# Merging three parts of a GpSimd block and moving a normalisation and a key spread in a pipelined two-layer attention kernel

## The chip, the cores and the metric

The kernel runs on one core of a Trainium2 chip. The core has five engines that run their own instruction streams side by side and wait for each other on semaphores: TensorE (PE in the profile; PEld is its weight load), VectorE (DVE), ScalarE (ACT), GpSimd (POOL) and SyncE (SP, which only starts transfers here). The metric is the device time of one execution, in microseconds (us). Lower is better.

## The reference

Sixteen batches of x (128 rows of 128) pass through four sublayers, each added to x behind a gate `tanh(g)`. Cut to what matters here:

```python
x = x + tanh(g_xattn[0]) * L0_xattn(ctx, layernorm(x), ...)   # 16 heads of 64; keys: 77 context rows + 128 own rows
x = x + tanh(g_ffn[0])   * L0_ffn(layernorm(x), ...)          # 128 -> 512, gelu, 512 -> 128, butterfly weights
x = x + tanh(g_xattn[1]) * L1_xattn(layernorm(x), ctx, ...)   # 16 heads of 8, top 32 of 77 keys, softmax
x = x + tanh(g_ffn[1])   * L1_ffn(layernorm(x), ...)          # router: each row goes to 1 of 8 experts
# layernorm(x) = (x - mean) / sqrt(var + 1e-5)
```

The change touches how three of these layer norms are worked out in time: `(x - mean) * (var + eps) ** -0.5`, where VectorE makes mean and variance, GpSimd the power, and VectorE the normalised rows.

## The kernel before

The sublayers are run as a software pipeline over the batches. `run_steps` (L243) calls each engine's `step` 21 times, i = 0 to 20: steps 0 to 5 and 16 to 20 are written out, steps 6 to 15 are a hardware loop. In step i the batches in flight are P = i, A = i-1, A2 = i-2, B = i-3, C = i-4 and E = i-5, each where it exists (0 to 15). P is staged, A and A2 are in the first attention, A2 then goes into the feed-forward, B leaves it and starts the second attention, C and E finish that and the router. A step has 8 slots, 0 to 7, and each engine's list of work for a slot is written out by hand; nothing is reordered afterwards, so what stands first on an engine runs first.

Per step, what matters here:

- VectorE: `maxima` (L1477, tile `negmax`) in every slot, for the first softmax; `top_32` (L1516) in every slot, four rounds of MAX8 and MATCH_REPLACE8 for two heads (L1531, L1537), with a callback `between` after two of the four rounds; in slot 0 `residual` and `statistics` of B (tiles `b_st`, `b_mv`), in slot 3 those of A2 (`f_st`, `f_mv`), then those of E (`c_st`, `c_mv`). `statistics` releases GpSimd's `rsqrt`; `normal` (L1502) waits for what `rsqrt` makes and writes `b_z`, `f_z` or `r_z`. Before the change `normal` of B and of A2 stand in `between`.
- GpSimd: `rsqrt` (L501: L504, then the power, L506); `normalise` (L494, L498) of the first softmax's four groups of heads; `below_max` (L514, L517) and `keep_top` (L520, L524) of the second softmax, whose exponentials ScalarE makes in between; `spread_keys` (L508, L510), the block-diagonal keys `kbd` of the second attention (printed as `wT`), needed in slot 4; `add_rows`, `copy_keys`, `stage_inputs`.
- ScalarE: everything goes through L1188; the tile tells what it is: `prob` is the first softmax's exponentials (`exps`), `raw` the second attention's scores and exponentials, `p1T` its transposed probabilities, `kvT` the keys of the next batch, which free bank M.
- TensorE: `second_scores` (L923) waits for `p1T` to be read out of bank X; `down` (L903) waits for `kvT` to be read out of bank M; `context_T` (L726 on `c_z`) waits for `b_q`.

The layer norms of the inputs need a reciprocal root for all 16 batches: `roots` (L442), on GpSimd, nine dependent instructions, each waiting for the one before. It is called for batch 0 ahead of the steps, for batches 1 to 3 in step 0, and for the 12 others in three parts: part 0 in step 2 slot 6, part 1 in step 3 slot 2, part 2 in step 3 slot 6. The first use of its result is `stage_inputs` in step 4 slot 4. Behind part 2 stand, in slot 7 of step 3, `below_max` of batch 0 and `normalise` of batch 2. ScalarE's list there is: second scores out, second exponentials of batch 0 (which wait for that `below_max`), then `keys_out` (`kvT`).

Steps 17 to 20 have no A, so TensorE has little to do and `top_32` is the bulk of the work. Behind step 20 the expert tiles are run.

Of the kernel before, what the change touches and what calls it, by code (L numbers as in the profile page):

```python
# [24 lines left out]
def flamingo_kernel(nc, t, out):  # L25
# [25 lines left out]
    with ExitStack() as ctx:  # L51
# [353 lines left out]
        def _(pool):  # L405
# [33 lines left out]
                ins.then_inc(s["rs_step"], 1)  # L439
                pool.wait_ge(s["rs_step"], count[0])  # L440

            def roots(b0, b1, parts=(0, 1, 2)):  # L442

                var_x, var_c = ln_x[:, b0:b1, 1], ln_c[:, b0:b1, 1]
                rx, rx2, rc, exponent = (a[:, b0:b1] for a in (rs_x, rs_x2, rs_c, half))
                if 0 in parts:
                    pool.wait_ge(s["st_x"], 2 if b1 == 1 else 2 * NB)
                    then(g.tensor_scalar(rx, var_x, EPS, 1.0, ALU.add, ALU.mult))
                    then(g.tensor_tensor(rx, rx, exponent, ALU.pow))
                if 1 in parts:  # L450
                    then(g.tensor_tensor(rx2, rx, rx, ALU.mult))
                    then(g.tensor_tensor(rx2, rx2, var_x, ALU.mult))
                    then(g.tensor_scalar(rx2, rx2, EPS, 1.0, ALU.add, ALU.mult))
                    then(g.tensor_tensor(rx2, rx2, exponent, ALU.pow))
                    then(g.tensor_tensor(rx, rx, rx2, ALU.mult))
                if 2 in parts:
                    pool.wait_ge(s["st_c"], 2 if b1 == 1 else 2 * NB)
                    then(g.tensor_scalar(rc, var_c, EPS, 1.0, ALU.add, ALU.mult))
                    then(g.tensor_tensor(rc, rc, exponent[0:NK, :], ALU.pow))

            roots(0, 1)
            pool.wait_ge(s["ld_gain"], 64)
# [170 lines left out]
            def step(i, at):  # L633
                P, A, A2, B, C, E = (at(n) for n in range(6))
                for slot in range(SLOTS):
                    if i == 16 and slot == 0:
                        sort_constants()
                    if (i, slot) == (0, 7):
                        coefficients()
                    if (i, slot) == (2, 2):  # L640
                        biases()
                    if (i, slot) in UP_AT:
                        up_part(UP_AT[i, slot])
                    if (i, slot) in DOWN_AT:
                        down_part(DOWN_AT[i, slot])
                    if slot == 0:
                        if C is not None:
                            keep_top(C, 0)
                        if B is not None:
                            rsqrt(B, b_mv, b_rs, "b_stats", "b_eps", "brs_ready")  # L650
                    if slot == 1:
                        if B is not None:
                            if i == 3:
                                pool.wait_ge(s["c_bo"], 1)
                            add_rows(B, bo, "bz_ready", "xo_added")
                        if C is not None:
                            below_max(C, 1)
                        if A is not None:
                            normalise(A, 0)
                    if slot == 2:  # L660
                        if C is not None:
                            keep_top(C, 1)
                        if A is not None:
                            copy_keys(A)
                        if B is not None:
                            spread_keys(B)
                    if slot == 3:
                        if C is not None:
                            below_max(C, 2)
                        if A2 is not None:  # L670
                            rsqrt(A2, f_mv, f_rs, "f_stats", "f_eps", "frs_ready")
                        if E is not None:
                            rsqrt(E, c_mv, c_rs, "c_stats", "c_eps", "crs_ready")
                        if A is not None:
                            normalise(A, 1)
                    if slot == 4:
                        if A2 is not None:
                            if i == 2:
                                pool.wait_ge(s["c_ffnb"], 2)
                            add_rows(A2, ffn_bias, "fz_ready", "xb_added")  # L680
                        if C is not None:
                            keep_top(C, 2)
                        if P is not None:
                            stage_inputs(P)
                    if (i, slot) == (0, 4):
                        roots(1, 4)
                    if (i, slot) in ((2, 6), (3, 2), (3, 6)):
                        roots(4, NB, {(2, 6): (0,), (3, 2): (1,), (3, 6): (2,)}[i, slot])
                    if slot == 5:
                        if C is not None:  # L690
                            below_max(C, 3)
                        if A is not None:
                            normalise(A, 2)
                        if E is not None:
                            keep_input(E)
                    if slot == 6 and C is not None:
                        keep_top(C, 3)
                    if slot == 7:
                        if B is not None:
                            below_max(B, 0)  # L700
                        if A is not None:
                            normalise(A, 3)
                    for b in PLACE_AT.get((i, slot), ()):
                        place_row(b)
# [693 lines left out]
        def _(dve):  # L1398
# [213 lines left out]
            def step(i, at):  # L1612
                P, A, A2, B, C, E = (at(n) for n in range(6))
                for slot in range(SLOTS):
# [14 lines left out]
                    if slot == 0 and B is not None:  # L1629
                        reach(dve, "y_psum", B, 1)  # L1630
                        reach(dve, "xb_added", B, 1)
                        residual(B, batch(xs, B), M[:, 0:D], 2, "x2_ready")
                        statistics(B, batch(xs, B), b_st, b_mv, "x2_ready", "b_stats")
                    if slot == 3 and A2 is not None:
                        reach(dve, "o_psum", A2, QUADS)
                        residual(A2, batch(xs, A2), OA[:, 0:D], 0, "x1_ready")
                        statistics(A2, batch(xs, A2), f_st, f_mv, "x1_ready", "f_stats")
                    if slot == 7 and E is not None:
                        if i == 5:
                            dve.wait_ge(s["ld_router"], 32)  # L1640
# [17 lines left out]
                        inverses(A, 1)  # L1658

                    def between():  # L1660
                        if slot == 0 and B is not None:
                            normal(B, batch(xs, B), b_z, b_mv, b_rs, "brs_ready", "bz_ready")
                        if slot == 3 and A2 is not None:
                            normal(A2, batch(xs, A2), f_z, f_mv, f_rs, "frs_ready", "fz_ready")
                        if slot in (1, 5, 7) and A is not None:
                            inverses(A, slot // 2)

# [56 lines left out]
```

## Time and profile before

| | |
|---|---|
| runs | 796.77, 798.46, 798.1 us; median 798.1, mean 797.8 |
| the profiled execution | 796.77 us, of which its span is 795.0 us and 1.8 us lie around it |
| PE busy | 717.2 us, 90% of the span |
| DVE busy | 574.9 us, 72% |
| ACT busy | 463.9 us, 58% |
| POOL busy | 452.4 us, 57% |
| mean granted TensorE clock | 0.927 of 2.4 GHz |

The busy shares are averages over stages that differ. From 218 to 598 us the ten steps of the loop repeat every 37.9 us. From about 640 to 722 us steps 17 to 20 run, then the expert tiles until 795. In the chain of work that ended last PE has 44% of the span and DVE 30%.

### The profile page before, as it was taken

The numbers are of one execution on the slowest core, as the hardware profiler recorded it, in microseconds if no ns is written. First come the engines' busy times: TensorE is split into PE (matmuls) and PEld (weight loads), VectorE is DVE, ScalarE is ACT, GpSimd is POOL, SyncE is SP. The second block draws the span as 40 slices with busy tenths as digits, with TensorE's granted clock in tenths as the row PEclk, the third lists the DMA queues.
The fourth block names the chain that finished last, engine by engine and source line by source line (L and its number), as shares of the span: only waits on it lengthen the run. The fifth ranks groups of instructions, "written<-read, shape, count | busy, mean of one in ns | idle before, by whom it ended". The sixth has DMA issues, their size and how long they took to land.

```text
span 795.0 us, 17992 instructions
## 1 busy us (share of the span) xinstructions
PE 717.2 (90%) x4442; PEld 575.6 (72%) x4442; DVE 574.9 (72%) x3758; ACT 463.9 (58%) x1226; POOL 452.4 (57%) x705
## 2 busy tenths in 40 slices
PE   5899989999999999999999999999999965752896
PEld 5766677778787877777787787777877854541886
DVE  2755525788887979797888887879788899964222
ACT  2265567686767676767677676768576734220221
POOL 6275747665665747474847565656566445642243
PEclk9689999999999999999999999999999985555799
DMA  6200099930000000000000000000000000101772
GB/s 196 63 1 1 1 292 304 298 113 1 2 2 0 0 0 0 0 0 0 0 0 0 0 0 0 0 0 0 0 1 2 2 0 15 47 15 53 209 219 67
DMA packets 38531, 37.85 MB, mean 48 GB/s; under 512 B 3632, under 2 KB 34247, under 8 KB 38482
## 3 DMA queue, kind: packets, MB, share of 16 engines
q1 hardware_dynamic: 32984, 27.76, 12.7%
q10 hardware_dynamic: 3994, 6.36, 2.8%
q0 software_dynamic: 1504, 3.17, 1.1%
q8 instruction: 20, 0.33, 0.2%
q14 instruction: 29, 0.24, 0.1%
HBM read 16.28 MB, written 21.45 MB: 47 GB/s over the span
## 4 chain that ended last, share of the span: by engine, by line
PE 44%; DVE 30%; ACT 11%; issue 7%; SPq 3%; POOL 2%; DMA 2%; another core or an unknown queue 1%; DVEq 1%; ACTq 0%; POOLq 0%
DVE raw L1537 12%; DVE m L1531 9%; PE bank L854 8%; PE bank L726 6%; PE bank L881 4%; PE bank L842 4%; ACT prob L1188 4%; DVE negmax L1479 3%; PE bank L1160 3%; PE bank L871 3%; PE bank L1170 3%; PE bank L872 2%; ACT raw L1188 2%; PE bank L903 2%; PE bank L940 2%
## 5 line engine op out<-in xcount | busy, mean ns | idle before, releaser
L1537 DVE MATCH_REPLACE8 raw<-m,raw 128x77 f32<-128x77 f32 x1024 | 220.1, 222 | 0.0
L1531 DVE MAX8 m<-raw 128x8 f32<-128x77 f32 x1024 | 189.3, 226 | 1.1 <-DVE raw L1537 0.6
L1188 ACT ACTIVATE prob<-bank,negmax 128x205 f32<-128x205 f32 x256 | 108.3, 428 | 99.0 <-DVE negmax L1479 98.7
L498 POOL TENSOR_TENSOR prob<-prob,inv 128x820 f32<-128x820 f32 x64 | 99.4, 1553 | 64.4 <-DVE inv L1484 64.4
L1479 DVE TENSOR_REDUCE negmax<-bank 128x2 f32<-128x410 f32 x128 | 74.2, 580 | 80.9 <-PE bank L854 79.0
L517 POOL TENSOR_TENSOR raw<-raw,m 128x616 f32<-128x616 f32 x64 | 77.8, 1216 | 93.3 <-DVEq L1513 93.3
L854 PE MATMUL bank<-kvT,g_sb 128*128 128x205 f32 x512 | 123.8, 365 | 0.0
L854 PEld LDWEIGHTS bank<-kvT,g_sb 128*128 128x128 f32 x512 | 83.0, 190 | 10.2
L940 PEld LDWEIGHTS bank<-v,p1T 77*128 77x128 f32 x512 | 73.4, 213 | 14.7 <-issue 4.5
L1537 DVE MATCH_VALUE_LOAD raw<-m,raw 128x8 f32 x1024 | 78.0, 76 | 0.0
L940 PE MATMUL bank<-v,p1T 77*128 (+1 forms) x512 | 70.6, 265 | 8.2 <-ACT p1T L1188 3.9
L842 PE MATMUL bank<-kvT,a_w 128*128 128x128 f32 x512 | 69.2, 279 | 1.1 <-ACT z_sb L1188 0.7
L871 PE MATMUL bank<-ptc,kv_ctx 77*128 77x512 f32 x128 | 67.0, 605 | 3.2 <-issue 2.8
L881 PE MATMUL bank<-b_w,z_sb 128*128 128x128 f32 x512 | 69.7, 280 | 0.0
L726 PE MATMUL bank<-ident,prob 128*77 128x128 f32 (+1 forms) x512 | 66.9, 274 | 0.0
L881 PEld LDWEIGHTS bank<-b_w,z_sb 128*128 128x128 f32 x512 | 64.5, 194 | 2.4 <-issue 0.5
L872 PE MATMUL bank<-ptl,kv_lat 128*128 128x512 f32 x128 | 65.5, 592 | 0.0
L842 PEld LDWEIGHTS bank<-kvT,a_w 128*128 128x128 f32 x512 | 63.2, 194 | 2.1 <-ACT z_sb L1188 1.5
L1188 ACT ACTIVATE g_sb<-bank 128x512 f32<-128x512 f32 x64 | 38.3, 599 | 35.8 <-PE bank L842 35.8
L726 PEld LDWEIGHTS bank<-ident,prob 128*77 128x77 f32 (+1 forms) x512 | 58.1, 145 | 0.9 <-issue 0.5
L726 PE MATMUL bank<-ident,raw 128*77 128x128 f32 (+1 forms) x280 | 48.8, 306 | 10.4 <-DMA raw<-in_L_xattn_Wq 5.6
L1188 ACT ACTIVATE p1T<-bank 77x512 f32<-77x512 f32 x64 | 38.0, 594 | 31.1 <-PE bank L726 31.1
(232 smaller groups left out, 1337.7 us busy)
## 6 DMA issues: line engine op xcount, KB each, us to landing
z_sorted<-no_row SPq DMA_DIRECT2D x1, 17415.0 KB, 64.8
b_w<-in_L_ffn_W ACTq DMA_DIRECT2D x23, 256.0 KB
z_tile<-z_sorted SPq DMA_DIRECT2D x23, 129.0 KB, 2.6
w<-in_L_ffn_W SPq DMA_DIRECT2D x8, 256.0 KB, 4.6
raw<-in_L_xattn_Wkv SPq DMA_DIRECT2D x2, 512.0 KB, 5.7
xs<-in_x SPq DMA_DIRECT2D x1, 960.0 KB, 6.9
cx<-in_ctx SPq DMA_DIRECT2D x1, 577.5 KB
raw<-in_L_xattn_Wq SPq DMA_DIRECT2D x1, 512.0 KB, 3.7
```

The lines of the kernel that those rows point to most:

```text
L498: g.tensor_tensor(p, p, inv[:, 4 * q:4 * q + 4].unsqueeze(2).to_broadcast([128, 4, KV]), ALU.mult).then_inc(s["p_norm"], 1)
L726: return nc.tensor.transpose(dst, src, ident[0:rows, 0:rows])
L842: last = mm(GZ[:, 128 * n:128 * n + 128], a_w[:, 4 * q + n, :], kvT[:, NK:KV], start=True, stop=True)
L854: last = mm(dst[:, n, :], g_sb[:, (p // 2) % 2, 2 * (p % 2) + n, :], kvT[:, :], start=False, stop=(n == 1), skip_group_check=True)
L871: mm(GZ[:, :], kv_ctx[:, :], ptc[:, :, :].rearrange("p h q -> p (h q)"), start=True, stop=False)
L872: mm(GZ[:, :], kv_lat[:, :], ptl[:, :, :].rearrange("p h q -> p (h q)"), start=False, stop=True)\
L881: last = mm(OA[:, 0:D], z_sb[:, n, :], b_w[:, 4 * q + n, :], start=(q == 0 and n == 0), stop=(q == QUADS - 1 and n == 3))
L940: last = mm(M[:, c:c + D1 + 1], p1T[:, n, :], v1[:, bass.ds(b, 1), 4 * q + n, :].squeeze(1), start=True, stop=True)
L1188: return nc.scalar.activation(dst, src, f, **kw)
L1479: v.tensor_reduce(negmax[:, 2 * p:2 * p + 2], s_bank[p % 2][:, 0:2 * KV].rearrange("p (h n) -> p h n", h=2), AX_X, ALU.max, negate=True).t ...
L1531: v.max(m8[:, h, r, :], sw[:, h, src, :]).then_inc(s[name], 1)
L1537: v.match_replace(sw[:, h, 1, :], m8[:, h, r, :], sw[:, h, src, :], TAKEN)\
```

## The change

Four edits, all of order; no instruction is added or taken away.

1. VectorE: `normal` of B (slot 0) and of A2 (slot 3) no longer stand in `between`, half way through `top_32`, but right behind `statistics`, ahead of the slot's `maxima`.
2. GpSimd: `spread_keys` moves from slot 2 to slot 0, behind `rsqrt` of B.
3. GpSimd: `roots(4, NB)` is no longer in three parts; all nine instructions stand in step 3 slot 6.
4. In `roots`, the two instructions for the context come ahead of the last two for x.

```diff
-                if 0 in parts:
-                    pool.wait_ge(s["st_x"], 2 if b1 == 1 else 2 * NB)
...
+                then(g.tensor_scalar(rx2, rx2, EPS, 1.0, ALU.add, ALU.mult))
+                pool.wait_ge(s["st_c"], 2 if b1 == 1 else 2 * NB)
+                then(g.tensor_scalar(rc, var_c, EPS, 1.0, ALU.add, ALU.mult))
+                then(g.tensor_tensor(rc, rc, exponent[0:NK, :], ALU.pow))
+                then(g.tensor_tensor(rx2, rx2, exponent, ALU.pow))
+                then(g.tensor_tensor(rx, rx, rx2, ALU.mult))
...
                         if B is not None:
                             rsqrt(B, b_mv, b_rs, "b_stats", "b_eps", "brs_ready")
+                            spread_keys(B)
...
                         if A is not None:
                             copy_keys(A)
-                        if B is not None:
-                            spread_keys(B)
...
-                    if (i, slot) in ((2, 6), (3, 2), (3, 6)):
-                        roots(4, NB, {(2, 6): (0,), (3, 2): (1,), (3, 6): (2,)}[i, slot])
+                    if (i, slot) == (3, 6):
+                        roots(4, NB)
...
                         statistics(B, batch(xs, B), b_st, b_mv, "x2_ready", "b_stats")
+                        normal(B, batch(xs, B), b_z, b_mv, b_rs, "brs_ready", "bz_ready")
...
                         statistics(A2, batch(xs, A2), f_st, f_mv, "x1_ready", "f_stats")
+                        normal(A2, batch(xs, A2), f_z, f_mv, f_rs, "frs_ready", "fz_ready")
...
                     def between():
-                        if slot == 0 and B is not None:
-                            normal(B, batch(xs, B), b_z, b_mv, b_rs, "brs_ready", "bz_ready")
-                        if slot == 3 and A2 is not None:
-                            normal(A2, batch(xs, A2), f_z, f_mv, f_rs, "frs_ready", "fz_ready")
                         if slot in (1, 5, 7) and A is not None:
```

VectorE's list in slot 3 of a step, before. The rows with `negmax` are the maxima of two heads, `c_mv` belongs to batch E, `raw` and `m` to `top_32`; in brackets the semaphores that a row waits for.

```order
L1500 BN_AGGR f_mv<-f_st 128x2 [waits f_stats]
L1479 TENSOR_REDUCE negmax<-bank 128x2 [waits s_psum]
L1491 SCALAR_TENSOR_TENSOR rows_out<-bank,tg,xs 128x128 [waits xo_added,o1_psum]
L1497 BN_STATS c_st<-rows_out 128x6 [waits x3_ready]
L1500 BN_AGGR c_mv<-c_st 128x2 [waits c_stats]
L1484 RECIPROCAL inv<-rowsum 128x4 [waits exp_done]
L1531 MAX m<-raw 128x8 [waits sc_ready]
L1531 MAX m<-raw 128x8
L1537 MATCH_REPLACE raw<-m,raw 128x77 [waits topk_even] x2
L1531 MAX m<-raw 128x8 [waits topk_even] x2
L1537 MATCH_REPLACE raw<-m,raw 128x77 [waits topk_even] x2
L1504 TENSOR_SCALAR f_z<-xs,f_mv,f_rs 128x128 [waits frs_ready]
```

The same place with the change (its file is four lines shorter from here on):

```order
L1496 BN_AGGR f_mv<-f_st 128x2 [waits f_stats]
L1500 TENSOR_SCALAR f_z<-xs,f_mv,f_rs 128x128 [waits frs_ready]
L1475 TENSOR_REDUCE negmax<-bank 128x2 [waits s_psum]
L1487 SCALAR_TENSOR_TENSOR rows_out<-bank,tg,xs 128x128 [waits xo_added,o1_psum]
L1493 BN_STATS c_st<-rows_out 128x6 [waits x3_ready]
L1496 BN_AGGR c_mv<-c_st 128x2 [waits c_stats]
L1480 RECIPROCAL inv<-rowsum 128x4 [waits exp_done]
```

`f_z` has moved ahead of ten other rows, and its wait for GpSimd's power now directly follows the statistics that release it. In slot 0 `b_z` moves in the same way ahead of `negmax`.

GpSimd's list at the end of step 3 and the start of step 4, before: behind the `normalise` of slot 5 (`prob`), the last part of `roots`, then `below_max`, `normalise` and `keep_top`.

```order
L498 TENSOR_TENSOR prob<-prob,inv 128x820 [waits inv_ready,exp_done]
L458 TENSOR_SCALAR rs_c<-ln_c 77x12 [waits st_c]
L459 TENSOR_TENSOR rs_c<-rs_c,half 77x12 [waits rs_step]
L517 TENSOR_TENSOR raw<-raw,m 128x616 [waits topk_done,rs_step]
L498 TENSOR_TENSOR prob<-prob,inv 128x820 [waits inv_ready,exp_done]
L524 TENSOR_TENSOR raw<-raw 128x308 [waits e_done]
```

And with the change:

```order
L495 TENSOR_TENSOR prob<-prob,inv 128x820 [waits inv_ready,exp_done]
L447 TENSOR_SCALAR rs_x<-ln_x 128x12 [waits st_x]
L448 TENSOR_TENSOR rs_x<-rs_x,half 128x12 [waits rs_step]
L449 TENSOR_TENSOR rs_x<-rs_x 128x12 [waits rs_step]
L450 TENSOR_TENSOR rs_x<-rs_x,ln_x 128x12 [waits rs_step]
L451 TENSOR_SCALAR rs_x<-rs_x 128x12 [waits rs_step]
L453 TENSOR_SCALAR rs_c<-ln_c 77x12 [waits st_c,rs_step]
L454 TENSOR_TENSOR rs_c<-rs_c,half 77x12 [waits rs_step]
L455 TENSOR_TENSOR rs_x<-rs_x,half 128x12 [waits rs_step]
L456 TENSOR_TENSOR rs_x<-rs_x 128x12 [waits rs_step]
L514 TENSOR_TENSOR raw<-raw,m 128x616 [waits topk_done,rs_step]
```

Seven instructions more stand ahead of the `below_max` (`raw<-raw,m`) of batch 0.

## Rows read from the trace of the kernel before

**Rows 1.** Windows: busy time of each engine in three stretches, in us.

```profile
core 0: us, PE busy (x) PEld busy (x) DVE busy (x) ACT busy (x) POOL busy (x), PEclk, DMA share, GB/s
218.00:256.00 38.00, 37.38 (x240) 29.96 (x238) 31.77 (x219) 26.70 (x72) 23.00 (x34) 1.00 0.00 1
641.00:648.00 7.00, 6.17 (x26) 5.29 (x25) 6.42 (x51) 1.53 (x4) 4.35 (x4) 0.51 0.00 0
640.00:680.00 40.00, 27.16 (x127) 21.71 (x127) 37.35 (x287) 14.71 (x30) 22.57 (x27) 0.64 0.03 11
```

**Rows 2.** Waits of TensorE, 218 to 598 us: waiter, releaser, sum in us, times, longest.

```profile
PEld bank L923 <- ACT p1T L1188: 3.5, 10, 0.3
PE bank L903 <- ACT kvT L1188: 3.1, 10, 0.3
...
PE bank L726 <- ACT b_q L1188: 2.4, 10, 0.2
```

**Rows 3.** Timeline, VectorE, slot 0: start, us, line, operation, [idle before it <- releaser].

```profile
331.06 0.18 DVE L1500 BATCH_NORM_AGGREGATE b_mv<-b_st 128x2 f32<-128x6 f32 x1
333.26 0.58 DVE L1479 TENSOR_REDUCE negmax<-bank 128x2 f32<-128x410 f32 x1 [2.03 <-PE bank L854]
...
335.15 0.34 DVE L1504 TENSOR_SCALAR b_z<-xs,b_mv,b_rs 128x128 f32 x1
335.41 0.38 DVE L1531 MAX8 m<-raw 128x8 f32<-128x77 f32 x2
```

**Rows 4.** Timeline of GpSimd in the same slot 0: the power of `rsqrt`.

```profile
331.71 0.55 POOL L506 TENSOR_TENSOR b_rs<-b_rs,half 128x1 f32<-128x1 f32 x1
```

**Rows 5.** Timeline of VectorE, slot 3 of the same step.

```profile
345.34 0.18 DVE L1500 BATCH_NORM_AGGREGATE f_mv<-f_st 128x2 f32<-128x6 f32 x1
345.94 0.58 DVE L1479 TENSOR_REDUCE negmax<-bank 128x2 f32<-128x410 f32 x1 [0.42 <-PE bank L854]
...
349.14 1.04 DVE L1504 TENSOR_SCALAR f_z<-xs,f_mv,f_rs 128x128 f32 x1
350.10 0.37 DVE L1531 MAX8 m<-raw 128x8 f32<-128x77 f32 x2
```

**Rows 6.** Timeline of ScalarE in slot 3: second probabilities out.

```profile
347.39 0.58 ACT L1188 ACTIVATE p1T<-bank 77x512 f32<-77x512 f32 x1
```

**Rows 7.** Timeline of TensorE behind it, in slot 4.

```profile
348.96 0.68 PE L923 MATMUL bank<-wT,b_q 128*128 128x308 f32 x2
```

**Rows 8.** Timeline of GpSimd, steps 2 and 3: `roots(4, NB)` in three parts.

```profile
100.36 2.29 POOL L449 TENSOR_TENSOR rs_x<-rs_x,half 128x12 f32<-128x12 f32 x1
...
121.11 0.21 POOL L451 TENSOR_TENSOR rs_x<-rs_x 128x12 f32<-128x12 f32 x1
...
124.34 0.21 POOL L455 TENSOR_TENSOR rs_x<-rs_x 128x12 f32<-128x12 f32 x1
...
135.03 0.20 POOL L458 TENSOR_SCALAR rs_c<-ln_c 77x12 f32<-77x12 f32 x1
135.31 2.28 POOL L459 TENSOR_TENSOR rs_c<-rs_c,half 77x12 f32<-77x12 f32 x1
138.99 1.22 POOL L517 TENSOR_TENSOR raw<-raw,m 128x616 f32<-128x616 f32 x1 [1.40 <-DVEq L1513]
```

**Rows 9.** Timeline of ScalarE, end of step 3.

```profile
140.71 0.73 ACT L1188 ACTIVATE raw<-raw 128x616 f32<-128x616 f32 x1
```

**Rows 10.** Timeline of TensorE, start of step 4.

```profile
141.72 1.16 PE L903 MATMUL bank<-wd,f_h 128*128 128x128 f32 x8
```

**Rows 11.** Timeline of TensorE, step 17: idle time before it in brackets.

```profile
640.81 0.33 PE L726 MATMUL bank<-ident,b_z 128*128 128x128 f32 x1 [3.05 <-DVE c_z L1548]
```

**Rows 12.** Timeline of VectorE, step 20: a wait for `rsqrt` with no cover.

```profile
721.12 0.35 DVE L1504 TENSOR_SCALAR r_z<-rows_out,c_mv,c_rs 128x128 f32<-128x128 f32 x1 [1.14 <-POOL c_rs L506]
```

**Rows 13.** Timeline of GpSimd, step 16, slot 0.

```profile
598.32 0.56 POOL L506 TENSOR_TENSOR b_rs<-b_rs,half 128x1 f32<-128x1 f32 x1
```

**Rows 14.** Timeline of VectorE, step 16, slot 0.

```profile
598.34 0.58 DVE L1479 TENSOR_REDUCE negmax<-bank 128x2 f32<-128x410 f32 x1 [2.17 <-PE bank L854]
```

More of the change, by code:

```diff
@@ L440, in then, with roots @@
                 pool.wait_ge(s["rs_step"], count[0])
-            def roots(b0, b1, parts=(0, 1, 2)):
+            def roots(b0, b1):
                 var_x, var_c = ln_x[:, b0:b1, 1], ln_c[:, b0:b1, 1]
                 rx, rx2, rc, exponent = (a[:, b0:b1] for a in (rs_x, rs_x2, rs_c, half))
-                if 0 in parts:
-                    pool.wait_ge(s["st_x"], 2 if b1 == 1 else 2 * NB)
[L448 to L459, printed above, removed]
+                pool.wait_ge(s["st_x"], 2 if b1 == 1 else 2 * NB)
+                then(g.tensor_scalar(rx, var_x, EPS, 1.0, ALU.add, ALU.mult))
+                then(g.tensor_tensor(rx, rx, exponent, ALU.pow))
+                then(g.tensor_tensor(rx2, rx, rx, ALU.mult))
+                then(g.tensor_tensor(rx2, rx2, var_x, ALU.mult))
+                then(g.tensor_scalar(rx2, rx2, EPS, 1.0, ALU.add, ALU.mult))
[4 more added lines that the diff above has]
+                then(g.tensor_tensor(rx, rx, rx2, ALU.mult))
             roots(0, 1)
```

## The prediction, made before the changed kernel was run

> **What bounds the kernel now.** First the windows, for each stage. In the loop TensorE works 37.38 us of every 38 at a granted clock of 1.00, VectorE 31.77 [rows 1]: TensorE is the bound, and a step can gain no more than the 0.62 us it is not at work. In steps 17 and 18 it is the other way round: VectorE works 37.35 of 40 us, TensorE 27.16 [rows 1]. Then the waits, for what holds TensorE up in the loop. Over ten steps it waits 3.1 us for `kvT` and 2.4 us for `b_q`, and its weight load 3.5 us for `p1T` [rows 2]: 0.3, 0.24 and 0.35 us a step. The first hangs on TensorE's own scores and is not touched. The other two are ends of chains through VectorE and ScalarE: slots 0 to 2 (`negmax`, exponentials, `b_q`), slots 3 and 4 (`negmax`, exponentials, `p1T`). Last the timelines, for what stands around the moved instructions.
>
> **The loop, slot 0 (gain).** `b_mv` starts at 331.06, GpSimd's power starts at 331.71 and ends at 332.26 [rows 3, 4]. VectorE then does nothing until the scores for `negmax` arrive, after 2.03 us idle, at 333.26 [rows 3]. So `b_z`, put ahead of `negmax`, runs at about 332.3 to 332.7, inside a wait that is there anyway, and costs nothing. From its old place it goes: 335.15 to 335.41 is 0.26 us [rows 3]. Everything on VectorE from there to slot 3 comes 0.26 us earlier against TensorE, and with it `b_q`. What hides it is TensorE's lateness; with the cover gone it costs a whole round trip to GpSimd (below).
>
> **The loop, slot 3 (about even).** Here the cover is short: `negmax` waited 0.42 us, starting at 345.94 [rows 5]. An `f_z` that follows `f_mv` must wait for GpSimd. The only such wait seen with nothing in it is that of `r_z` in step 20, 1.14 us idle [rows 12]; in slot 0 the power ends 1.20 us after `b_mv` starts [rows 3, 4], which agrees. With `f_mv` starting at 345.34 [rows 5], `f_z` starts at about 346.6 and `negmax` 0.26 later, at 346.9: 0.95 us late. Queued behind it are E's residual and statistics, `inv` and `top_32`. In exchange `f_z` leaves the middle of `top_32`: 349.14 to 350.10 is 0.96 us [rows 5]. It takes that long there and not `b_z`'s 0.34 [rows 3]; in the old place GpSimd's `prob` multiply runs at the same time, in the new one GpSimd waits for `c_mv`. I take 0.34 for the new place, 1.04 as the other end. So the `negmax` of slot 4 comes 0.96 - 0.95, or 0.0 us, earlier by this, and 0.26 by slot 0: 0.26 to 0.29, say 0.29 with the small pauses between instructions. One thing could spoil it: ScalarE's `p1T` of slot 3 also comes 0.95 late, at 348.34 for 347.39, and ends at 348.92 [rows 6]; `second_scores` reads the bank it empties and starts at 348.96 [rows 7]. All of it shifted by slot 0's 0.26, and TensorE by its 0.24: it just fits. The Trainium skill (SBUF — State Buffer, section "SBUF: two separate sides") says that VectorE and GpSimd share one pair of ports, which an instruction holds whole while the other waits. By that the place next to an idle GpSimd gives the short `f_z`, and the sum stays as it is; if the length went with the tile, it would be rival 2's.
>
> **Steps 4 to 15.** 0.29 us for each of steps 5 to 15 is -3.2 us; step 4 has no batch E and only part of the chain, -0.2 us. The bounds are 0 and 0.62 a step.
>
> **Spread keys, and the order inside `roots`: nothing.** The spread moves into GpSimd's wait for `b_z`, and `negmax` or `below_max` wait for nothing on it; its reader is slot 4. With the two root instructions for the context ahead of two for x, the same nine run before anything reads them.
>
> **Step 16 (loss).** Here GpSimd first makes the constants of the sort, and its power for `b_rs` runs at 598.32 to 598.88 [rows 13], while `negmax` starts at 598.34 [rows 14]. With `b_z` ahead, `negmax` starts at about 598.95 + 0.26 = 599.2: 0.87 late, less the 0.26 taken out: +0.6 us.
>
> **Steps 17 and 18 (loss).** No `negmax` is left to wait for, VectorE is the bound, and each moved `normal` exposes the round trip that half a `top_32` covered: slot 0 and slot 3 of step 17, slot 0 of step 18. Three times 1.1 us (1.14 by [rows 12], less a pause that was there) is +3.3 us. The bounds are 2.5 and 3.5.
>
> **The nine roots in one block (loss).** The three parts took 0.28 + 2.29 + 0.08 = 2.65 us, 121.11 to 124.55 and a pause, 3.5, and 135.03 to 137.59, 2.6 [rows 8]. The first two stood where GpSimd had time; what they free gains nothing, as TensorE is saturated in steps 2 and 3. Together, starting at 135.03, they end at 143.8. `below_max` of batch 0, which ran at 138.99 [rows 8], starts there, and 1.22 us later, at 145.08, the second exponentials, which ran at 140.71 [rows 9]: 4.4 us late. Behind these on ScalarE stands `kvT`, behind `kvT` on TensorE `down`, at 141.72 [rows 10]. TensorE stops for 4.4 us, and as it has no spare time in the steps that follow, all of it stays: +4.4 us. From both sides: 4.0 and 4.7.
>
> **TensorE's clock behind that stop (loss).** After an idle 3.05 us [rows 11] the granted clock was 0.51 for the 7 us from 641 to 648, that is 1.2 GHz for nearly all of it [rows 1]. A stop of 4.4 us is longer, and it stands where TensorE is saturated, so half of the slow stretch is lost: 3.5 us if all of it is filled with work, 0 if the clock stays up. I take 3.0, near the row, since part may fall into the stop. The Trainium skill (TensorE: Matmul & The Clock Gate, section "Why this matters for your kernels") warns against long gaps between bursts of matmuls because the clock falls back. By it the sum holds; without it, it would be 3 us less.
>
> **The sum.** -3.2 - 0.2 + 0.6 + 3.3 + 4.4 + 3.0 = +7.9 us. The profiled execution, 796.8 us with 1.8 outside its span, becomes 804.7. It was the fastest of the three; their mean is 797.8, so I forecast 805.7 us.
>
> **Rivals.**
> 1. The clock stays at 2.4 GHz through the stop: 802.7. For: one stop, with a busy TensorE on both sides. Against: the same was so in step 17. 0.18.
> 2. Slot 3 does not come out even: `f_z` stays at 1.04 us, `negmax` is 1.65 late and `p1T` with it, and TensorE waits some 0.5 us more a step instead of 0.29 less. 11 x 0.8 = 8.8 more: 814.5. Against: GpSimd has nothing to do at that moment. 0.08.
> 3. Faster. The loop's period is set by the chain and not by TensorE's work (its busy time may hide waits, since ends of matmuls are modelled), so that both 0.26 and 0.96 come back in each step while the slot 3 wait hides. 11 x 1.2 = 13.2 for 3.2: 795.7. It decides from 1.0 us a step on, where it pays the losses. Against: the 0.62 us of [rows 1]. 0.05.
> 4. The block does not stop TensorE, since `below_max` or the exponentials have cover I don't see; then neither stop nor clock: 7.4 less, 798.3. Against: the row of [rows 9] followed its releaser at once, and `down` followed `kvT`. 0.07.
>
> **Chances.** My forecast has 0.62, within 803.5 to 808.5. Differences within 0.2% (1.6 us) can't be told from none; slower by more: forecast and rivals 1 and 2, 0.88; the same: rival 4, 0.07; faster: rival 3, 0.05. The range takes in the forecast and rival 1 with their bounds, 800.8 to 809.5.
>
> **What would show it.** In the timeline of TensorE an idle of about 4.4 us ahead of `down` in step 4, and the granted clock at 0.50 for some us behind it; GpSimd's nine roots in a row up to about 143.8. In the loop a period of 37.6 us for 37.9, `f_z` at 0.34 us right behind its power, the `negmax` behind it starting 0.9 us late, TensorE's waits for `b_q` gone. In steps 17 and 18 three idles of 1.1 us on VectorE ahead of `b_z`, `f_z`, `b_z`. I am wrong if the loop's step changes by more than 0.3 us either way from 37.6, or if TensorE doesn't stop.

## The result, and the profile after

| | before | after |
|---|---|---|
| runs, us | 796.77, 797.78, 798.1, 798.46 | 823.84, 824.0, 827.6, 827.65 |
| median | 797.9 | 825.8 |
| profiled execution (span) | 796.77 (795.0) | 824.25 (822.5) |

The ratio is 1.035, 95% interval 1.032 to 1.039: 27.9 us slower. The forecast was 7.9 us more, 805.7, in a range of 800.8 to 809.5. The direction was right and the size 3.5 times too small.

To place the 28 us I read the start of `b_mv` (once a step, VectorE's timeline) in every trace. The columns are traces: before, after, and four of the experiments below. What lies outside the steps differs too: the changed kernel reaches `b_mv` of step 3 2.6 us later (112.74 for 110.18) and needs 3.5 us less behind step 20, so that the steps' 28.5 us are 27.5 in the spans.

| step, `b_mv` to `b_mv`, us | before | after | a_spread2 | b_normals | b_roots | b_loop |
|---|---|---|---|---|---|---|
| 3 | 33.73 | 40.12 | 39.64 | 37.12 | 38.73 | 34.06 |
| 4 | 35.56 | 37.63 | 37.60 | 36.23 | 36.45 | 35.53 |
| 5 | 37.97 | 38.51 | 37.54 | 37.53 | 37.96 | 37.54 |
| 6 to 15, each | 37.86 | 38.76 | 37.53 | 37.54 | 37.84 | 37.53 |
| 16 | 37.28 | 40.49 | 37.75 | 37.73 | 37.26 | 37.26 |
| 17 | 33.39 | 37.54 | 35.63 | 35.63 | 33.39 | 33.39 |
| 18, to `c_mv` | 10.78 | 13.82 | 11.89 | 11.89 | 10.78 | 10.78 |
| sum | 567.3 | 595.7 | 575.3 | 571.5 | 573.0 | 563.9 |

The loop did not go from 37.9 to 37.6, it went to 38.8. VectorE's timeline in slot 0 of step 9, the place of [rows 3]:

```profile
345.33 0.18 DVE L1496 BATCH_NORM_AGGREGATE b_mv<-b_st 128x2 f32<-128x6 f32 x1
346.58 2.27 DVE L1500 TENSOR_SCALAR b_z<-xs,b_mv,b_rs 128x128 f32 x1 [1.06 <-POOL b_rs L503]
348.76 0.57 DVE L1475 TENSOR_REDUCE negmax<-bank 128x2 f32<-128x410 f32 x1
349.26 0.37 DVE L1527 MAX8 m<-raw 128x8 f32<-128x77 f32 x2
```

GpSimd's beside it, the place of [rows 4]:

```profile
345.71 0.19 POOL L501 TENSOR_SCALAR b_rs<-b_mv 128x1 f32<-128x1 f32 x1 [1.02 <-DVE b_mv L1496]
345.99 0.55 POOL L503 TENSOR_TENSOR b_rs<-b_rs,half 128x1 f32<-128x1 f32 x1
346.50 2.26 POOL L507 TENSOR_TENSOR wT<-k1T,head_mask 128x1232 f32<-128x1232 f32 x1
```

`b_z` takes 2.27 us for the 0.34 of [rows 3]. It begins 0.08 us after the spread (printed as `wT`) and ends 0.09 us after it. `b_z` takes 2.25 to 2.28 us in all 16 steps that have a B. The power that releases `b_z` is the instruction right ahead of the spread, so the two always start together. Slot 3 went as forecast, VectorE and, from ScalarE's timeline, `p1T` ([rows 5, 6]):

```profile
360.57 0.18 DVE L1496 BATCH_NORM_AGGREGATE f_mv<-f_st 128x2 f32<-128x6 f32 x1
361.81 0.35 DVE L1500 TENSOR_SCALAR f_z<-xs,f_mv,f_rs 128x128 f32 x1 [1.06 <-POOL f_rs L503]
362.07 0.58 DVE L1475 TENSOR_REDUCE negmax<-bank 128x2 f32<-128x410 f32 x1
```

```profile
363.52 0.58 ACT L1184 ACTIVATE p1T<-bank 77x512 f32<-77x512 f32 x1
```

TensorE's waits from 218 to 598 us, from the waits of all engines (us in total, times, longest), beside [rows 2]:

```profile
PE bank L722 <- ACT b_q L1184: 6.3, 10, 0.6
...
PE bank L899 <- ACT kvT L1184: 3.0, 10, 0.3
...
PE bank L867 <- ACT g_sb L1184: 2.8, 10, 0.3
```

The wait for `b_q`, which was to go from 2.4 us to nothing, went to 6.3, and one for `g_sb` is new with 2.8. Windows of one loop step and of the place behind the stop ([rows 1]):

```profile
229.00:267.00 38.00, 36.76 (x232) 29.02 (x231) 32.34 (x218) 26.21 (x72) 22.88 (x32) 1.00 0.00 1
150.00:154.00 4.00, 3.89 (x20) 3.89 (x21) 0.83 (x3) 0.98 (x3) 1.96 (x4) 0.57 1.09 272
```

The roots, in GpSimd's timeline, then the exponentials behind them and TensorE ([rows 8, 9, 10]):

```profile
139.05 0.20 POOL L447 TENSOR_SCALAR rs_x<-ln_x 128x12 f32<-128x12 f32 x1
139.34 2.29 POOL L448 TENSOR_TENSOR rs_x<-rs_x,half 128x12 f32<-128x12 f32 x1
...
147.57 0.21 POOL L456 TENSOR_TENSOR rs_x<-rs_x 128x12 f32<-128x12 f32 x1
147.86 1.22 POOL L514 TENSOR_TENSOR raw<-raw,m 128x616 f32<-128x616 f32 x1
```

```profile
149.11 0.72 ACT L1184 ACTIVATE raw<-raw 128x616 f32<-128x616 f32 x1 [4.26 <-POOL raw L514]
149.74 0.33 ACT L1184 ACTIVATE kvT<-bank 128x205 f32<-128x205 f32 x1
```

```profile
150.11 1.71 PE L899 MATMUL bank<-wd,f_h 128*128 128x128 f32 x8 [4.35 <-ACT kvT L1184]
```

This part is as forecast but for its start, 4.0 us later than 135.03: a block of 8.7 us, TensorE stopped for 4.35. The clock behind it was 0.57 on average over 4 us, which is 1.2 GHz for 0.86 of 4, 3.4 us: about 1.7 us lost, not 3.0.

### The profile page after: what moved, and what is told of

It reads as the page before. It is cut to its first block, busy times and chain, and to the rows that moved or that the text cites. A ratio compares the mean times of both kernels' runs of the same rounds, so it can differ in the third digit from the quotient of the medians.

```text
span 822.5 us, 17993 instructions
## 1 busy us (share of the span) xinstructions
PE 727.6 (88%) x4442; PEld 579.1 (70%) x4442; DVE 594.8 (72%) x3758; ACT 460.3 (56%) x1226; POOL 453.1 (55%) x705
## 2 busy tenths in 40 slices
DMA packets 38531, 37.85 MB, mean 46 GB/s; under 512 B 3632, under 2 KB 34247, under 8 KB 38482
## 3 DMA queue, kind: packets, MB, share of 16 engines
q1 hardware_dynamic: 32984, 27.76, 12.3%
## 4 chain that ended last, share of the span: by engine, by line
PE 51%; DVE 23%; issue 9%; POOL 6%; ACT 5%; SPq 3%; DMA 2%; DVEq 0%; another core or an unknown queue 0%; POOLq 0%; ACTq 0%
DVE raw L1533 9%; PE bank L850 9%; PE bank L722 8%; DVE m L1527 6%; PE bank L877 4%; PE bank L867 4%; PE bank L868 4%; PE bank L838 4%; PE bank L919 3%; PE bank L936 3%; DVE negmax L1475 3%; PE bank L1156 3%; PE bank L1166 2%; ACT prob L1184 2%; PE bank L899 2%
## 5 line engine op out<-in xcount | busy, mean ns | idle before, releaser
L936 PEld LDWEIGHTS bank<-v,p1T 77*128 77x128 f32 x512 | 75.1, 217 | 15.1 <-issue 4.7
L936 PE MATMUL bank<-v,p1T 77*128 (+1 forms) x512 | 72.4, 269 | 8.1 <-ACT p1T L1184 3.9
L867 PE MATMUL bank<-ptc,kv_ctx 77*128 77x512 f32 x128 | 69.0, 621 | 9.0 <-ACT g_sb L1184 6.0
L1184 ACT ACTIVATE g_sb<-bank 128x512 f32<-128x512 f32 x64 | 38.3, 599 | 38.0 <-PE bank L838 37.9
L919 PE MATMUL bank<-wT,b_q 128*128 128x308 f32 x128 | 52.4, 494 | 3.2 <-ACT p1T L1184 2.7
```

Source lines behind the costliest of these rows:

```text
L867: mm(GZ[:, :], kv_ctx[:, :], ptc[:, :, :].rearrange("p h q -> p (h q)"), start=True, stop=False)
L936: last = mm(M[:, c:c + D1 + 1], p1T[:, n, :], v1[:, bass.ds(b, 1), 4 * q + n, :].squeeze(1), start=True, stop=True)
L1184: return nc.scalar.activation(dst, src, f, **kw)
```

## The experiments

Labels that begin with a_ are edits of the changed kernel, those with b_ of the kernel before. Medians are in us; the kernel before, run beside them, had 796.8 to 798.5.

**1. a_spread2: `spread_keys` alone back in slot 2.**

```diff
                             rsqrt(B, b_mv, b_rs, "b_stats", "b_eps", "brs_ready")
-                            spread_keys(B)
...
                             copy_keys(A)
+                        if B is not None:
+                            spread_keys(B)
```

> The changed kernel with `spread_keys` alone put back into slot 2. Theory 1 (the pair): `b_z` takes 2.27 us in the changed kernel because `spread_keys` starts on GpSimd at the same moment and VectorE's instruction stands until it ends. Then `b_z` is back at 0.34 us in all 16 steps, the loop's period falls from 38.8 to between 37.6 and 37.9 us, and the total from 825.8 to 804 to 808, the forecast on record. Theory 2 (the place): `b_z` is long because it directly follows its own release, or the time goes into the round trip to GpSimd; then `b_z` stays above 1 us or the period above 38.5, and the total stays within 3 us of 825.8.

Measured 807.5 (806.0 to 808.6), ratio 1.013 [1.010, 1.016]. VectorE's timeline:

```profile
339.53 0.18 DVE L1497 BATCH_NORM_AGGREGATE b_mv<-b_st 128x2 f32<-128x6 f32 x1
340.77 0.34 DVE L1501 TENSOR_SCALAR b_z<-xs,b_mv,b_rs 128x128 f32 x1 [1.06 <-POOL b_rs L503]
341.74 0.58 DVE L1476 TENSOR_REDUCE negmax<-bank 128x2 f32<-128x410 f32 x1 [0.62 <-PE bank L851]
```

One line moved back takes 18.3 us away. (The spans differ by 18.2: 20.4 in the steps and 0.6 ahead of them, less 2.8 behind step 20.) `negmax` has 0.62 us of wait left behind the short `b_z`; the long one uses that up and is 1.93 - 0.62 = 1.31 late. The loop's step differs by 38.76 - 37.53 = 1.23. Theory 1 holds: it is the pair.

**2. b_spread0: the spread in slot 0, the normals in their old place.**

```diff
                             rsqrt(B, b_mv, b_rs, "b_stats", "b_eps", "brs_ready")
+                            spread_keys(B)
...
                             copy_keys(A)
-                        if B is not None:
-                            spread_keys(B)
```

> The kernel before with only `spread_keys` moved to slot 0. Theory 1 (the pair): here `b_z` still stands half way through `top_32`, 3.4 us behind the power, so the spread (332.3 to 334.5 in the step shown) is over before it; `negmax` and MAX8 are not of the kind that stands. `b_z` stays at 0.34 us, the loop at 37.9, the total within 2 us of 797.9. Theory 2 (the spread in slot 0 is costly by itself, through GpSimd's queue or VectorE's other work): the loop goes to 38.3 or more and the total to 803 or more.

Measured 802.1 (800.2 to 803.2), ratio 1.005 [1.003, 1.006]: neither number came. The loop stayed at 37.85, as theory 1 said, but steps 16 to 18 took 0.60, 1.82 and 1.65 us more. VectorE in slot 0 of steps 9 and 17, GpSimd in step 17:

```profile
338.18 0.33 DVE L1503 TENSOR_SCALAR b_z<-xs,b_mv,b_rs 128x128 f32 x1
...
636.82 0.18 DVE L1499 BATCH_NORM_AGGREGATE b_mv<-b_st 128x2 f32<-128x6 f32 x1
...
638.35 1.97 DVE L1503 TENSOR_SCALAR b_z<-xs,b_mv,b_rs 128x128 f32<-128x128 f32 x1
```

```profile
637.99 2.25 POOL L510 TENSOR_TENSOR wT<-k1T,head_mask 128x1232 f32<-128x1232 f32 x1
```

In the loop, `negmax`'s wait of 2 us puts `b_z` behind the end of the spread. In steps 17 and 18 there is no `negmax`, so half a `top_32` puts it into the spread, and in step 17 it stands until 640.3; in step 16 it catches the end of it, 0.95 us. The three excesses over 0.34 (0.61, 1.63, 1.65) are nearly the whole of the loss. A fourth, 0.42 in step 3, cannot be told from the differences that this step shows anyway (experiment 10). The mechanism was right, my list of the places where it acts was not.

**3. b_normals: the two `normal` moved and nothing else.**

```diff
                         statistics(B, batch(xs, B), b_st, b_mv, "x2_ready", "b_stats")
+                        normal(B, batch(xs, B), b_z, b_mv, b_rs, "brs_ready", "bz_ready")
...
                         statistics(A2, batch(xs, A2), f_st, f_mv, "x1_ready", "f_stats")
+                        normal(A2, batch(xs, A2), f_z, f_mv, f_rs, "frs_ready", "fz_ready")
...
-                        if slot == 0 and B is not None:
-                            normal(B, batch(xs, B), b_z, b_mv, b_rs, "brs_ready", "bz_ready")
-                        if slot == 3 and A2 is not None:
-                            normal(A2, batch(xs, A2), f_z, f_mv, f_rs, "frs_ready", "fz_ready")
```

> The kernel before with only the two `normal` moved. Theory 1: both run beside an idle GpSimd, 0.34 us each; the loop's period is 37.6 us (the recorded -0.29 a step), and the exposed round trips of steps 16 to 18 cost 3.9, so the total is 797.9 - 3.4 + 3.9 = 798.4, between 796 and 800. Theory 2 (the wait ahead of `negmax` is what costs): period 38.5 or more, total 806 or more.

Measured 801.4 (800.4 to 803.7), ratio 1.005 [1.002, 1.007], above the 800 of theory 1. The loop's step is 37.54 (0.32 less) and steps 16 to 18 cost 0.45, 2.24 and 1.11, 3.8 us for the 3.9 forecast. What lies above is in steps 3 and 4, 3.4 and 0.7 us, which no theory had (experiments 6 and 10). In step 3 TensorE waits 2.3 us, as it does in experiments 6 and 10 too; of these three traces, only here does the granted clock go to 1.2 GHz behind it, for 3.4 us, which costs the other 1 to 1.5 us.

**4. b_roots: only `roots` changed,** as in the first hunks of the diff of the change.

> The kernel before with only `roots` changed: one block of nine, the context ahead of the last two. Theory 1: TensorE stops for 4.4 us ahead of `down` in step 4 and has 1.7 us less behind it from the clock (3.4 us at half, as in the changed kernel), nothing else moves: 804.0, between 803 and 805. As the prediction had it, with 3.0 us for the clock: 805.3. Rival: what the changed kernel lost ahead of step 4 (4.0 us by the start of the block) comes from the roots too; then 808.

Measured 806.0 (802.9 to 807.0), ratio 1.010 [1.006, 1.013]. Steps 3 and 4 together take 75.2 us for 69.3: 5.9 more, of which 4.34 are TensorE's stop and 1.5 the clock. Behind them no step differs by more than 0.02. The median is 2 us above that sum. The trace has 2.4 us already at `b_mv` of step 3, before the block begins, and experiment 7 shows such a shift in the kernel before too.

**5. Three forms of the pair.** a_half: half the spread, 8 heads of 16, in slot 0 and the other half in slot 2. a_stt and a_acc: another instruction for `normal`, the spread in slot 0.

```diff
-                            spread_keys(B)
+                            spread_keys(B, 0, H // 2)
...
+                        if B is not None:
+                            spread_keys(B, H // 2, H)
```

```diff
-                v.tensor_scalar(dst[:, :], x, mv[:, 0:1], rs[:, 0:1], ALU.subtract, ALU.mult).then_inc(s[done], 1)
+                v.scalar_tensor_tensor(dst[:, :], x, mv[:, 0:1], rs[:, 0:1].to_broadcast([128, D]), ALU.subtract, ALU.mult)\
+                    .then_inc(s[done], 1)
```

```diff
-                v.tensor_scalar(dst[:, :], x, mv[:, 0:1], rs[:, 0:1], ALU.subtract, ALU.mult).then_inc(s[done], 1)
+                v.tensor_scalar(dst[:, :], x, mv[:, 0:1], rs[:, 0:1], ALU.subtract, ALU.mult, accum_out=z_sum[:, :])\
+                    .then_inc(s[done], 1)
```

> The changed kernel with half of `spread_keys` (8 of 16 heads) behind the power in slot 0 and the other half in slot 2. If VectorE's instruction stands exactly as long as GpSimd's, then with a spread of about 1.15 us `b_z` takes about 1.2 us for 2.27. Of those 0.85 us more than 0.34, 0.62 us still lies in `negmax`'s wait in slot 0 (its idle with the spread in slot 2), so the loop's period is 37.55 + 0.2 = 37.8 us, and the total about 807.5 + 2 (loop) + 2.5 (steps 16 to 18) = 812, between 809 and 814. Rival: the length of `b_z` does not follow the spread's length; then it stays near 2.3 us and the total near 825.

> The changed kernel with `normal` written as a scalar_tensor_tensor (same arithmetic: subtract the mean, multiply by the root as a broadcast operand) instead of a tensor_scalar; `spread_keys` stays in slot 0. In both traces only the tensor_scalar forms `b_z`, `f_z` and `r_z` are longer beside GpSimd; the scalar_tensor_tensor of the residuals takes 0.35 us whether GpSimd works or not. If it is the form of the instruction that stands still, `b_z` is 0.35 us with the spread beside it and the total is 805 to 809, as with the spread back in slot 2. Rival: whatever VectorE reads and writes in SBUF at that moment stands; then 2.3 us and 825.

> The changed kernel with `normal` as the tensor_scalar form that also writes the sum of its output (into a tile nobody reads); `spread_keys` stays in slot 0. The trace so far: tensor_scalar and scalar_tensor_tensor with both operands in SBUF stand beside GpSimd, scalar_tensor_tensor with its first operand in PSUM does not, nor do MAX8, MATCH_REPLACE8, BN_STATS (one operand, in SBUF). If an instruction stands only where it uses a second port (two SBUF operands, or one operand read at double rate), this form, with one operand at single rate, runs free: `b_z` at 0.3 to 0.5 us beside the spread, total 806 to 812 (its accumulator read costs a little more in every place). The Trainium skill (SBUF — State Buffer, section "Who interferes with whom") states it so. Rival: any elementwise instruction from SBUF to SBUF stands; then 2.3 us and 825 or more.

With the sum written out, the values of this form are not those of the layer norm; sizes and places are the same, so its time can be read. Measured: a_half 810.4, a_stt 828.9, a_acc 806.2 (804.2 to 806.5). VectorE's timelines of a_half, a_stt and a_acc in the same slot, then GpSimd's of a_half and a_acc:

```profile
341.00 1.24 DVE L1505 TENSOR_SCALAR b_z<-xs,b_mv,b_rs 128x128 f32 x1 [1.06 <-POOL b_rs L503]
```

```profile
346.84 2.33 DVE L1500 SCALAR_TENSOR_TENSOR b_z<-xs,b_mv,b_rs 128x128 f32<-128x128 f32 x1 [1.06 <-POOL b_rs L503]
```

```profile
341.08 0.41 DVE L1501 TENSOR_SCALAR_CACHE_REDUCE b_z<-xs,b_mv,b_rs 128x128 f32 x1 [1.06 <-POOL b_rs L504]
341.41 0.08 DVE L1501 DVE_READ_ACCUMULATOR b_z<-xs,b_mv,b_rs 128x1 f32 x1
342.04 0.58 DVE L1476 TENSOR_REDUCE negmax<-bank 128x2 f32<-128x410 f32 x1 [0.55 <-PE bank L851]
```

```profile
340.93 1.23 POOL L510 TENSOR_TENSOR wT<-k1T,head_mask 128x616 f32<-128x616 f32 x1
```

```profile
341.00 2.26 POOL L508 TENSOR_TENSOR wT<-k1T,head_mask 128x1232 f32<-128x1232 f32 x1
```

The length of `b_z` follows that of the spread: 1.23 gives 1.24, 2.26 gives 2.27. With a_half the loop's step is 37.72 us, for the 37.8 expected. My expectation for a_stt fell: a scalar_tensor_tensor with both operands in SBUF stands just as long. It is not the name of the instruction. What stood was a tensor_scalar from SBUF to SBUF and a scalar_tensor_tensor with two operands in SBUF. What did not stand: the residual's scalar_tensor_tensor with its first operand in PSUM, 0.35 us beside GpSimd or not, and the accumulating tensor_scalar, which ran to its end in 0.41 us while the spread ran for 2.26. This last run also settles what the loop loses: its GpSimd has the changed kernel's list, with the spread in slot 0, and still the loop's step is 37.62 us for 38.76. The loss goes with the length of `b_z`, not with the spread's place in GpSimd's queue. The 3 us by which a_stt lies above the changed kernel are, in its trace, in step 16, where the clock stays at 1.2 GHz for 10.3 us and not 3.4. The Trainium skill (SBUF — State Buffer, section "Who interferes with whom") has this division: an instruction of VectorE contends with GpSimd when it has two SBUF inputs and GpSimd's instruction reads SBUF, or when it reads one tensor through both ports, which tensor_scalar can do, though not in the form that also writes out its accumulator. Three traces agree: 2.33 us in a_stt, 2.27 in the changed kernel, 0.41 in a_acc.

**6. b_early and b_loop: the normals early only where they pay.** b_early: up to step 15; b_loop: in steps 5 to 15.

```diff
+                early = (i is None or i == 5)
...
+                        if early:
+                            normal(B, batch(xs, B), b_z, b_mv, b_rs, "brs_ready", "bz_ready")
...
-                        if slot == 0 and B is not None:
+                        if slot == 0 and B is not None and not early:
```

and the same for A2 in slot 3; in b_early the condition is `(i is None or i < 16)`, where `i` is None in the hardware loop.

> The kernel before with the two `normal` early only up to step 15 (the hardware loop included), late as before in steps 16 to 18; nothing else changed. It takes the loop's gain without the exposed round trips: 11 steps of 0.33 us is 3.6, so 798.1 - 3.6 = 794.5 us, between 793 and 796.5. Rival (the losses of steps 16 to 18 come from something else than the exposed wait): still 800 to 801, as with the normals early everywhere.

> The kernel before with both `normal` early only in steps 5 to 15. The early form costs in step 3 (GpSimd's queue of copy, spread and a part of the roots stands ahead of the power: `f_z` waited 4.99 us, TensorE 2.3) and in step 4, and in steps 16 to 18 (exposed round trips). With both left out only the loop's gain stays: 11 x 0.32 = 3.5 us off 798.5, 795.0, between 794 and 796.5. Rival (the loop's gain is given back later): 798 to 799.5 again.

b_early measured 799.3 (794.7 to 800.2), ratio 1.000 [0.998, 1.002]: the gain did not show. Its trace says why. VectorE in slot 3 of step 3, then TensorE:

```profile
124.90 0.18 DVE L1500 BATCH_NORM_AGGREGATE f_mv<-f_st 128x2 f32<-128x6 f32 x1
130.07 0.35 DVE L1504 TENSOR_SCALAR f_z<-xs,f_mv,f_rs 128x128 f32<-128x128 f32 x1 [4.99 <-POOL f_rs L506]
```

```profile
132.74 0.79 PE L923 MATMUL bank<-wT,b_q 128*128 128x308 f32 x2 [2.30 <-ACT raw L1188]
```

GpSimd works through `copy_keys`, the spread and part 1 of the roots first, and its power for `f_rs` starts at 129.49. An early `f_z` waits that out ahead of `negmax`, 4.99 us, and TensorE then waits 2.3. Steps 3 and 4 take 2.0 and 0.7 us more and give back most of the loop's 3.6. b_loop, without steps 3 and 4, measured **794.0** (792.7 to 795.2), ratio 0.994 [0.992, 0.997]: 4 us faster than the kernel before. In its loop one wait of TensorE's matmuls is left, that for `b_q` is gone:

```profile
PE bank L903 <- ACT kvT L1188: 3.2, 10, 0.3
```

**7. n_before: the kernel before once more.**

> The kernel before once more, unchanged, for its trace. The kernels that differ from it only behind step 3 were already 1.5 to 3 us late by then, with a slow stretch of TensorE's clock near 109 us that the first trace does not have. If that is chance, this trace may have such a stretch too, and its times overlap with 796.4 to 801.1. If every profiled execution of the unchanged kernel is free of it, the early loss belongs to the changes.

Measured 799.1 (795.5 to 801.5). Its profiled execution reached `b_mv` of step 3 at 113.80 us, the first one at 110.18; from there on all steps agree within 0.04 us but for step 3 itself (33.92 for 33.73). Windows of TensorE's clock at the same place, this trace and the first:

```profile
110.00:114.00 4.00, 4.00 (x20) 3.42 (x19) 0.83 (x3) 0.60 (x1) 1.25 (x1) 0.59 1.10 335
```

```profile
110.00:114.00 4.00, 4.00 (x33) 3.58 (x31) 1.06 (x4) 1.82 (x6) 1.19 (x3) 1.00 1.10 332
```

So 3.6 us ahead of step 3 come and go with the execution, half of them by this slow stretch, and of the changed kernel's lateness there (112.74) nothing need be explained.

**8. b_loopB and b_loopA: one normal each,** in steps 5 to 15, the edit of b_loop for slot 0 or for slot 3 alone.

> The kernel before with only the `normal` of slot 0 (`b_z`) early, in steps 5 to 15. As the prediction had it: 0.26 us a step, the loop's period 37.6, total 795.6. Rival: slot 0 has slack of its own and the gain comes from slot 3; then the period stays within 0.1 of 37.87.

> The kernel before with only the `normal` of slot 3 (`f_z`) early, in steps 5 to 15. As the prediction had it: 0.96 us out of the middle of the sort against `negmax` 0.95 later, about even, the period within 0.1 of 37.87, total 797.5 to 798.5. Rival: the round trip is paid and the 0.96 hides; then the period rises to 38.2 or more; or the other way round, it falls to 37.6.

Slot 0 alone: step 37.59, a gain of 0.27, 794.9 us, ratio 0.995 [0.993, 0.997]. Slot 3 alone: step 37.81, a gain of 0.05, 796.4 us, ratio 0.998 [0.996, 1.000]. Both steps are as forecast, 0.26 and 0.03; the median of slot 3 alone (its executions took 793.7 to 799.7) is 1 us under the 797.5 to 798.5 expected.

**9. a_parts: the changed kernel with `roots` in three parts and old order. b_block: the kernel before with one block in the old order.**

> The changed kernel with `roots` in its three parts and old order again; normals and `spread_keys` as changed. The stop of 4.4 us ahead of `down` and the slow clock behind it (1.5 to 1.7) go: -6.0. But part 1 stands again in slot 2 of step 3, ahead of the power that `f_z` now waits for: TensorE waits about 2 us there. Total 825.8 - 6.0 + 2 = 821.8, between 820 and 824; step 3 takes 35 to 37 us from `b_mv` to `b_mv` for 40.1. If the edits were independent: 819.8.

> The kernel before with all nine roots in step 3 slot 6 but in the old order (the context last), one look. The order is worth nothing: block of 8.8 us and stop of 4.4 us as with the new order, step 3 and 4 together 5 to 6 us longer than 69.3 (33.75 + 35.55), depending on where a slow stretch falls. Rival: the order matters, and the stop differs by over 0.3 us from 4.4.

a_parts measured 819.8, 6.0 under the changed kernel. The interaction that I expected did not come: step 3 takes 35.16 us, and the sum of independent edits gives 819.8. Without the spread in slot 2, GpSimd's queue ahead of the power is 2.3 us shorter: `f_z` waits 2.21 us in step 3 for the 4.99 of b_early, and TensorE's wait behind it stays at the 0.52 of the kernel before. What steps 3 and 4 lose is the pair: TensorE waits 3.0 us for `g_sb` behind the long `b_z`, for 0.3.

With a_parts the four kernels with the roots in three parts are complete. The loop's step is 37.86 us with neither edit, 37.85 with the spread alone, 37.54 with the normals alone and 38.77 with both: neither costs the loop anything by itself.

b_block measured 802.15 in its one execution. TensorE and the window around its restart:

```profile
147.31 2.07 PE L900 MATMUL bank<-wd,f_h 128*128 128x128 f32 x8 [4.33 <-ACT kvT L1185]
```

```profile
145.00:152.00 7.00, 4.69 (x23) 4.69 (x24) 0.83 (x3) 2.03 (x4) 4.16 (x5) 0.52 1.10 292
```

The stop is 4.33, so the order inside is worth nothing. Here the clock fell during the stop and stayed at 1.2 GHz for nearly all of the 7 us: steps 3 and 4 take 75.9, 6.6 more for the 5 to 6 expected. Beyond the same stop it is 1.5 us in b_roots and 2.3 here.

**10. b_s3 and b_s4: the normals early in step 3 alone, in step 4 alone,** one execution each.

> The kernel before with both `normal` early in step 3 alone, one look. GpSimd's queue in slot 2 makes `f_z` wait 5.0 us (TensorE 2.3): step 3 takes 35.7 us for 33.8, the steps from 4 on are unchanged (35.55, then 37.97), so about +1.9 us in all. Rival: the loss only shows in step 4, and step 3 stays at 33.8.

> The kernel before with both `normal` early in step 4 alone, one look. `f_z` waits behind copy, spread and `below_max` on GpSimd, ScalarE's `p1T` comes late and TensorE waits 0.5 us for it: step 4 takes 36.2 us for 35.55, +0.7; step 5 is as before (37.97). As the prediction had it: step 4 gains 0.2.

Measured 798.65 and 798.62, too close to the kernel before (795.9 to 798.6 beside them) to tell by totals. By steps, step 3 takes 36.17 in b_s3 (2.0 to 2.5 more) and step 4 36.25 in b_s4 (0.7 more), the others are unchanged. Each loss stays in its step. The loss of step 3 is a range because the step takes 33.7 to 34.1 us in the six traces in which no edit acts there.

## Why the prediction missed

The step that failed is "Spread keys, and the order inside `roots`: nothing. The spread moves into GpSimd's wait for `b_z`", and with it, in the loop's slot 0, that `b_z` "costs nothing". Two edits were each placed in an idle time, the one on VectorE, the other on GpSimd, and it was the same time. Each alone is harmless in the loop (experiments 2 and 3); together `b_z` takes 2.27 us. From the traces, after less a_spread2: 0.5 in steps 3 and 4, 1.0 in step 5, 12.3 in the loop, 2.7, 1.9 and 1.9 in steps 16 to 18, 20.4 in all; in medians 18.3. The 0.5 is too low for the pair in steps 3 and 4, since a_spread2 has 6.8 us at 1.2 GHz around the stop and the changed kernel 3.4. In step 16 the delay also makes TensorE wait for 1.7 us, and the granted clock behind it, from 625 to 629 us, is 0.57.

The evidence was on the table. The prediction read in [rows 5] that `f_z` takes 1.04 us beside GpSimd's `prob` and `b_z` 0.34 without it, cited the rule of the shared ports from the Trainium skill (SBUF — State Buffer, section "SBUF: two separate sides"), and applied it to slot 3, where GpSimd was idle. It did not ask what GpSimd would do beside `b_z` once its own list had changed.

Point by point, the prediction's terms against the runs:

- Loop, steps 5 to 15: -3.2; b_loop has -0.43 in step 5 and -0.32 in each other, -3.6. Slot 0 and slot 3 apart: 0.27 and 0.05 for 0.26 and 0.03. Right, and in the changed kernel buried under the pair.
- Steps 3 and 4, but for the stop and the clock: nothing and -0.2. The 2.0 to 2.5 and 0.7 us of b_s3 and b_s4 are not losses of the changed kernel: they come from GpSimd's queue in slot 2, and the change shortens it. Its `f_z` waits 1.06 us in both steps, as priced. What was missed is the pair again, 1.2 us more of TensorE's waits for `g_sb`, and 0.4 for `p1T` in step 4, which was to fit. The rows of step 3:

```profile
125.74 0.35 DVE L1500 TENSOR_SCALAR f_z<-xs,f_mv,f_rs 128x128 f32<-128x128 f32 x1 [1.06 <-POOL f_rs L503]
```

```profile
119.24 1.12 PE L867 MATMUL bank<-ptc,kv_ctx 77*128 77x512 f32 x2 [1.16 <-ACT g_sb L1184]
```

- Step 16: +0.6; +0.45. Steps 17 and 18: +3.3; 2.24 + 1.11 = 3.35. Right.
- The stop: +4.4; 4.35. Right. The clock behind it: +3.0; 1.5 to 2.3, mis-sized, since the slow stretch lasted 3.4 us, or 6.8 and lay partly in the stop.
- Rival 2, `f_z` still at 1.04 us, did not happen, nor rivals 1, 3 and 4. What happened was no rival of the list.

The kernel that the forecast in effect priced is a_spread2: 8.1 us by its steps and 9.4 in medians, for 7.9. That this is so close is in part luck: its step 4 loses by the wait for `p1T` (0.5 us) where 0.2 was to be gained, and the clock term was too large by about as much. One part stays open: behind step 20 the changed kernel needed 71.7 us and a_parts 71.8, the kernel before 75.2 and 74.9, the others 73.1 to 75.8, with the same instructions there. The changed kernel's TensorE waited 9.3 us there for the first sorted tiles instead of 11.7, but that of a_parts waited 11.6, so this wait is not the whole cause. The clock rose at another moment from trace to trace; I did not test what of it is chance.

## What to carry to other kernels

When two engines' lists are both edited, draw the new timeline of the two together: an idle time that one instruction moves into is only free if the other engine's new work beside it leaves it alone. Price a step of VectorE by its row with GpSimd idle and by its row with GpSimd busy, and say for every new place which applies; where a step must run beside GpSimd, see whether a form with a single SBUF operand at single rate will do and still gives the right values. And an early wait that pays in the steady loop can lose in the steps around it, where the queue ahead of the releaser is longer: make it early in the loop only, which here gave 794.0 us.

## What the runs showed that I had not expected

- `b_z` beside the spread is not slowed in proportion: it ends within 0.1 us of it, 1.24 us beside 1.23 and 2.27 beside 2.26, and 1.97 when it started 0.36 us into a spread of 2.25.
- The accumulating tensor_scalar took 0.41 us beside the spread, and 0.08 for the read, where the plain one took 2.27 (0.34 without GpSimd). Its values were not those of the layer norm, so it is a reading of the time and not a replacement.
- A stop need not be long for the clock to fall behind it: 1.74 us of waiting in step 16 of the changed kernel was followed by 3.4 us at 1.2 GHz. Nor is it sure to fall: the stop of 2.3 us in step 3 was followed by it in b_normals and not in b_early or b_s3.
- The two profiled executions of the unchanged kernel differ by 3.6 us before step 3, by 0.2 in step 3 and then by hardly 0.04 us a step. From step 4 on, differences of under 1 us were legible in step lengths that no median of runs here could have shown.
